# Order of VectorE's and ScalarE's work at the ends of four quarters in a fused mixing and feed-forward kernel

## The diff under test

Three edits of order and one of a count. ScalarE's exponentials for the quarter after next move from behind the second to behind the fourth routed copy of the second group. The first quarter's absorption comes after 9 units of three iterations instead of 8; the number of units stays 16. VectorE adds tile 4 before it mixes tiles 2 and 3 of the next quarter, in each of the first three quarters (so far not in quarter 1), and adds tile 5 right behind these, before the first steps of the quarter after next and before the splitting of `down_w`. In the last quarter the mixings of tiles 5 to 7, the eight subtractions that give the low parts of the activations, and the routing weights come in another order.

```diff
--- before.py
+++ after.py
@@ -28,7 +28,7 @@
 UNROLL = 3
 UNITS = (SINK - 2) // UNROLL
 assert SINK == 2 + UNROLL * UNITS
-ABSORB = (8, 6, 8, 8)
+ABSORB = (9, 6, 8, 8)
 INV_TAU = 10.0
 RMS_EPS = 1.1920929e-07
 LN_EPS = 1e-05
@@ -999,7 +999,7 @@
                         act.wait_ge(sh_rd, n + 1)
                         nc.scalar.activation(rts[:, t % 2, :], RB[:, :], ACT.Copy,
                                              scale=rw[:, g, j:j + 1]).then_inc(rt_ok, 1)
-                        if prepares and (g, j) == (1, 1):
+                        if prepares and (g, j) == (1, 3):
                             sink_logits(q + 2)
                             sink_kernel(q + 2)
                         if j == 1:
@@ -1388,14 +1388,15 @@
                         if t == 0:
                             routing(q, 0)
                 else:
-                    mixing(q, GT + 1, par)
                     split_low(0, 0)()
-                    mixing(q, GT + 2, par, None, split_low(0, 1))
+                    mixing(q, GT + 1, par, None, split_low(0, 1))
                     split_low(0, 2)()
-                    mixing(q, GT + 3, par, None, split_low(0, 3))
                     routing(q, 0)
-                    for c in range(GT, IC):
-                        split_low(0, c)()
+                    mixing(q, GT + 2, par, None, split_low(0, 3))
+                    split_low(0, 4)()
+                    mixing(q, GT + 3, par, None, split_low(0, 5))
+                    split_low(0, 6)()
+                    split_low(0, 7)()
                 add_routed(q, 0)
                 if more:
                     softmaxes(q + 1)
@@ -1424,13 +1425,11 @@
                     last(q + 1)
                     ahead(0)
                     ahead(1)
-                if q == 1:
+                add_routed(q, GT)
+                if more:
                     ahead(2)
                     ahead(3)
-                add_routed(q, GT)
-                if more and q != 1:
-                    ahead(2)
-                    ahead(3)
+                add_routed(q, GT + 1)
                 if prepares:
                     first_logits(q + 2)
                     first_sums(q + 2)
@@ -1438,7 +1437,6 @@
                 if q == NQ - 2:
                     for c in range(IC // 2):
                         split_down(c)
-                add_routed(q, GT + 1)
                 if q == NQ - 2:
                     for c in range(IC // 2, IC):
                         split_down(c)
```

## The computation

```python
# layer 0, n = 4 streams of C = 128
h = einsum('bct,bcd->bdt', x, weights[condition])
h_norm = h * rsqrt(mean(h * h) + eps)
H_res = sinkhorn_log(h_norm @ W_res.T + H_res_base)     # 50 iterations, 4 x 4 for each row
H_pre = softmax(h_norm @ W_pre.T + H_pre_base)
H_post = softmax(h_norm @ W_post.T + H_post_base)
H_res = (1 - g) * I + g * H_res
y = einsum('btnc,btn->btc', h_streams, H_pre) @ W_branch
x1 = x + einsum('btij,btjc->btic', H_res, h_streams) + einsum('btc,btn->btnc', y, H_post)
# layer 1
c = x1 @ w_eff.T                                        # quantised weight + LoRA
shared = (relu(c @ up_w) ** 2) @ down_w
routed = ((c @ fc1_w @ expert_w) * sum(top2(c @ gate_w))) @ fc2_w
out = x1 + layernorm(shared + routed) * gamma + beta
```

## Where the time went without the edit

| | value |
|---|---|
| time, median of 3 runs | 773.81 us (773.72 to 774.16) |
| the profiled execution's own time | 778.54 us |
| its span | 776.8 us |
| TensorE busy | 710.9 us (92%) |
| VectorE busy | 629.9 us (81%) |
| ScalarE busy | 303.7 us (39%) |
| GpSimd busy | 351.9 us (45%) |
| chain that ended last | VectorE 53%, issue 22%, TensorE 17%, GpSimd 4% |

### One profiled run, no edit

How to read it: one execution, slowest core, us unless ns; L and a number is a source line. 1 busy time by engine, 2 the same in 40 slices (tenths; PEclk the granted TensorE clock), 3 DMA queues, 4 the chain that set the end, 5 groups by cost and what they waited for, 6 DMA issues and landing times.

```text
span 776.8 us, 11489 instructions
## 1 busy us (share of the span) xinstructions
PE 710.9 (92%) x2874; PEld 488.3 (63%) x2874; DVE 629.9 (81%) x3181; ACT 303.7 (39%) x600; POOL 351.9 (45%) x442
## 2 busy tenths in 40 slices
PE   5898998987999999399999997999999989799994
PEld 3883456887765675157656764575577646687783
DVE  7899978998998999969999999699999995602300
ACT  2262334522413571045224822562444136326522
POOL 4113328211707944058368732690895243035725
PEclk9998988997999999789999998999999989999998
DMA  7430007332000022012000110120002002000001
GB/s 217 162 93 18 0 1 284 96 111 81 0 1 14 29 88 89 0 42 68 1 14 28 39 30 0 42 69 0 14 28 69 14 28 68 1 15 14 28 4 51
DMA packets 22491, 37.92 MB, mean 49 GB/s; under 512 B 4233, under 2 KB 5385, under 8 KB 22433
## 3 DMA queue, kind: packets, MB, share of 16 engines
q1 hardware_dynamic: 22432, 37.25, 14.8%
HBM read 28.86 MB, written 8.39 MB: 48 GB/s over the span
## 4 chain that ended last, share of the span: by engine, by line
DVE 53%; issue 22%; PE 17%; POOL 4%; ACT 1%; DVEq 1%; DMA 0%; POOLq 0%
DVE x L1239 16%; PE sb L558 9%; DVE uv L1266 5%; DVE uv L1271 5%; DVE red L1270 4%; DVE red L1264 4%; DVE kt L1262 4%; DVE kt L1268 4%; PE rb L558 4%; PE ub L558 4%; DVE lz L1212 1%; DVE z L1347 1%; POOL x L448 1%; POOL z L454 1%; POOL xpre L429 1%
## 5 line engine op out<-in xcount | busy, mean ns | idle before, releaser
L558 PE MATMUL sb<-dn,rT 128*128 128x512 f32 x384 | 177.9, 606 | 7.7 <-DVE z L1347 7.7
L1239 DVE SCALAR_TENSOR_TENSOR x<-h,coef,x 128x128 f32<-128x128 f32 x464 | 157.0, 391 | 8.6 <-issue 8.3
L387 POOL TENSOR_TENSOR held<-none 128x1 f32<-128x1 f32 x64 | 15.0, 234 | 248.2 <-ACT junk L946 209.2
L558 PEld LDWEIGHTS sb<-dn,rT 128*128 128x128 f32 x384 | 72.0, 193 | 80.5 <-issue 69.3
L1347 DVE SCALAR_TENSOR_TENSOR z<-sb,rts 128x512 f32<-128x512 f32 x32 | 21.3, 667 | 73.5 <-issue 73.4
L558 PE MATMUL ub<-x1T_hi,w_hi 128*128 128x512 f32 x256 | 75.0, 415 | 2.5 <-ACT sel L969 1.5
L1271 DVE RECIPROCAL uv<-red 128x16 f32<-128x16 f32 (+1 forms) x356 | 71.9, 239 | 1.6 <-DVE red L1270 0.2
L1266 DVE RECIPROCAL uv<-red 128x16 f32<-128x16 f32 (+1 forms) x356 | 71.7, 239 | 0.0
L1262 DVE TENSOR_TENSOR kt<-kb,uv 128x64 f32<-128x64 f32 (+1 forms) x356 | 65.9, 222 | 5.3 <-DVE uv L1271 2.7
L558 PE MATMUL ub<-x1T_hi,w_lo 128*128 128x512 f32 x256 | 69.6, 394 | 0.0
L558 PE MATMUL ub<-x1T_lo,w_hi 128*128 128x512 f32 x256 | 68.9, 391 | 0.0
(11 more groups left out here) (215 smaller groups left out, 1385.8 us busy)
## 6 DMA issues: line engine op xcount, KB each, us to landing
xin<-in_x_dram SPq DMA_DIRECT2D x48, 256.0 KB, 2.9
x<-in_x_dram SPq DMA_DIRECT2D x32, 256.0 KB, 2.7
out_dram<-x SPq DMA_DIRECT2D x32, 256.0 KB, 2.0
dn<-in_L_ffn_up_w_dram SPq DMA_DIRECT2D x1, 2048.0 KB, 10.9
dn<-in_L_ffn_down_w_dram SPq DMA_DIRECT2D x1, 2048.0 KB, 10.3
h<-in_L_cond_weight_dram SPq DMA_DIRECT2D x1, 1024.0 KB, 9.0
z<-in_L_ffn_fc_w_dram SPq DMA_DIRECT2D x2, 512.0 KB, 8.6
rT<-in_L_cond_weights_dram SPq DMA_DIRECT2D x4, 64.0 KB, 5.2
```

Source lines behind the costliest of these rows:

```text
L558: return nc.tensor.matmul(o, lhsT=l, rhs=r, start=start, stop=stop)
L1239: v.scalar_tensor_tensor(xs, src, c, xs, ALU.mult, ALU.add).then_inc(mix, 1)
```

## Expected

VectorE was taken as the engine the chain runs through, TensorE trailing closely. Gains of 5 + 10 + 2.5 = 17.5 us off 773.8 gave 756.3 us, predicted as 756, range 750 to 763.

## Timing with the edit

New time over old: 0.9882, so faster.

The changed kernel takes 764.99 us (median of 4 runs, 763.38 to 765.63) against 773.81 us before: ratio 0.9882, 95% interval 0.9865 to 0.9899, so 8.8 us faster. Measured again later, beside 13 runs of the kernel before on another occasion, it took 766.69 us (766.11 to 767.27, 4 runs) against 778.34 us (773.29 to 780.08): ratio 0.9854, interval 0.981 to 0.9899, so 11.7 us. The changed kernel stayed within 4 us in all eight runs. The kernel before did not: its first four runs, 773.72 to 774.16 us, were near the low end of what it does.

The account below looks back on a forecast made before the run.

Parts of the forecast that it names:

- the absorption: First quarter's Sinkhorn: one unit of about 5 us moves into VectorE's 5.77 us wait for ScalarE, giving 5 us.
- the handovers of quarters 0 and 1: Ends of quarters 0 and 1: VectorE's 13.5 us idle time comes back, less 3.6 us for GpSimd, net 10 us.
- the last quarter: Handover of quarter 2 and last quarter: fewer subtractions before the second addition and earlier routing weights give 2.5 us.
- The slower path that it feared: Three handovers: VectorE stands in row sums awaiting exponentials, GpSimd doubles mixings; 6 us lost each, about 780 us; slower 0.04.
- The charge for GpSimd: Handovers of quarters 0 and 1: GpSimd's finish of tile 4 falls into a mixing, costing 1.8 us each, 3.6 in all.

## Afterwards

### Why the prediction was wrong in size and right in direction

The forecast was 756 us, range 750 to 763, faster with 0.93. The kernel got faster, to 765 us: a gain of 8.8 us (11.7 us in a second comparison) where 17.5 us had been summed. The sum was 5 us for the absorption, 10 us for the handovers of quarters 0 and 1, 2.5 us for the last quarter. All three terms were too large: alone, the absorption gave 3.0 us and the last quarter 0.2 us, which is within the noise, and the traces show 7.5 us in the two handovers. The handovers and the last quarter missed by 2.5 us each, the absorption by 2.

**The main cause of the gain** is the new order at the ends of quarters 0 and 1, of the exponentials together with the additions. With that order alone the kernel took 767.7 us beside 776.7 us for the kernel before, 9.0 of the up to 11.7 us. (The additions at the end of quarter 2 are part of that edit; from the first addition of quarter 2 to the first of quarter 3 it takes 139.1 us before and 139.3 with it, so nothing of the gain lies there.) In the kernel before, ScalarE's exponentials stood ahead of the third and fourth routed copies and waited for VectorE's mixings; TensorE, with one bank for the routed product, waited 12.54 us for a copy and finished the last shared product late, and VectorE stood idle 7.24 and 6.23 us before the last addition of the quarter. In the changed kernel that idle time is gone: from the addition of tile 6 to that of tile 7 it takes 0.56 us instead of 7.88 in quarter 0, and 0.56 instead of 6.87 in quarter 1. With the exponentials alone put back behind the second copy, TensorE waits 13.12 us again and the kernel takes 774.2 us instead of 766.7, so moving the additions alone does not bring the gain; whether moving the exponentials alone would was not run. This step of the forecast was right. It expected the last shared product about 15 us and 7 us earlier; counted from the new scales it starts 12.9 us and 6.2 us earlier. The slower path that it feared, VectorE held up in its row sums by the later exponentials, did not come: in quarter 0 it waits 0.15 us there.

**The charge for GpSimd was right in size, and in quarter 1 by another way.** The forecast took off 1.8 us in each of two handovers, as GpSimd's finish of tile 4 now runs beside a mixing. From the new scales to the addition of tile 6 it takes 41.83 us in quarter 0 and 41.84 in quarter 1, before 40.01 and 40.00. In quarter 0 it is the mixing: beside GpSimd's work 16 steps take 6.08 us instead of 4.29, VectorE's timeline of the changed kernel:

```profile
309.07 4.02 DVE L1239 SCALAR_TENSOR_TENSOR x<-h,coef,x 128x128 f32<-128x128 f32 x15
...
314.29 6.08 DVE L1239 SCALAR_TENSOR_TENSOR x<-h,coef,x 128x128 f32<-128x128 f32 x16
```

and GpSimd's:

```profile
312.50 2.77 POOL L454 TENSOR_TENSOR z<-z,gammab 128x512 f32<-128x512 f32 x1 [0.93 <-ACT z L953]
315.41 1.40 POOL L457 TENSOR_TENSOR x<-x,z 128x512 f32<-128x512 f32 x1
```

The product with gamma takes 2.77 us there and 1.27 us where VectorE does small Sinkhorn steps. In quarter 1 the same mixing keeps its 4.29 us. GpSimd's finish comes later, at 464.15 us, and what it slows are the two instructions of 192 columns that begin the logits of the quarter after next, 1.10 and 1.40 us long instead of 0.35 and 0.36. VectorE's timeline of the changed kernel and, below, of the kernel before:

```profile
458.46 4.29 DVE L1239 SCALAR_TENSOR_TENSOR x<-h,coef,x 128x128 f32<-128x128 f32 x16
...
464.56 1.10 DVE L1156 TENSOR_TENSOR lg<-sel,rms 128x192 f32<-128x192 f32 x1
465.69 1.40 DVE L1157 TENSOR_TENSOR lg<-lg,base 128x192 f32<-128x192 f32 x1
```

```profile
475.61 0.35 DVE L1156 TENSOR_TENSOR lg<-sel,rms 128x192 f32<-128x192 f32 x1
476.00 0.36 DVE L1157 TENSOR_TENSOR lg<-lg,base 128x192 f32<-128x192 f32 x1
```

That the second charge has the forecast's size is chance. The Trainium skill, "SBUF — State Buffer", section "Who interferes with whom", says that a VectorE instruction with two inputs in SBUF contends with a GpSimd instruction that reads SBUF; the trace agrees, with both sides slower in quarter 0 and VectorE alone in quarter 1, where the product with gamma takes 1.30 us.

**The handovers gave less than 10 us mainly because a new wait came.** The forecast took all of VectorE's idle time as gain, less GpSimd's charge, and put no wait in its place. In the changed kernel TensorE begins the next quarter's activations at 331.51 us, 7.1 us ahead of VectorE's last addition at 338.56; before it began at 350.60, with that addition at 350.87. But ScalarE cannot clear their banks: its program has the layer-norm squares and the normalising of tiles 6 and 7 first, and those of tile 7 need the last addition. ScalarE's timeline of the changed kernel:

```profile
338.68 0.20 ACT L944 ACTIVATE nmean<-zsum 128x1 f32<-128x1 f32 x1 [6.48 <-DVE z L1347]
...
343.01 0.81 ACT L953 ACTIVATE z<-z,lnr 128x512 f32<-128x512 f32 x1 [0.87 <-POOL lnr L445]
343.73 0.58 ACT L962 ACTIVATE rT<-ub 128x512 f32<-128x512 f32 x1
```

TensorE waits 6.28 us for that copy, comes back at the lower clock (four matmuls in 2.07 us, later in 1.08), the gate logits are late, and VectorE waits 2.78 us for them. From the last addition of quarter 0 to the routing weights it takes 15.6 to 17.2 us in three traces, before 14.3 to 14.4; in quarter 1 the new wait is smaller (TensorE 2.0 us, VectorE 1.1 in the same trace). Over the whole handover, to the first addition of the next quarter, 3.9 us are left in quarter 0 (mean 90.1 to 86.2) and 3.6 us in quarter 1 (89.1 to 85.5): 7.5 us instead of 10. Some 0.5 us of the difference is the reading: in the trace that the forecast used VectorE's idle times are 7.24 and 6.23 us, in four traces with the old order 6.99 and 5.95 on average. That this wait could be removed by another order on ScalarE was not tried.

**The step that failed most plainly in its reasoning is the absorption: 5 us forecast, about 3 measured.** The forecast read VectorE's 5.77 us wait for ScalarE from one trace and fitted a unit of 5 us into it. The wait is not a constant. While the weights are folded, TensorE's granted clock in the window 100 to 110 us was 0.73 and 0.78 in two traces of the kernel before, and 1.00 in two other traces with the same program up to that point; ScalarE comes free at about 117.1 and 117.9 us in the first two and at 113.8 and 114.0 in the others. VectorE then waits 5.77 and 5.86 us, or 1.78 and 1.86. With 9 units VectorE itself is the late one: it arrives at 116.4 to 117.5 us, and ScalarE waits for it 2.12 us in the changed kernel and 3.39 us in the kernel with this edit alone. The first logits of quarter 1 come at 184.9 and 185.1 us in the changed kernel, against 190.6 and 191.4 us with 8 units where the clock was low: about 6 us earlier. Where the clock was 1.00 they come at 186.6 and 186.8 us with 8 units, so the changed kernel is 1.4 to 1.9 us ahead, and the trace with this edit alone, at 187.0 us, is not ahead at all. Part of what the moved unit frees is lost behind it: in the first mixings VectorE waits 1.3 us more for a copy by ScalarE. Alone, the edit took the kernel to 773.7 us from 776.7. The Trainium skill, "TensorE: Matmul & The Clock Gate", Part 1, says that the throttled clock is the default and that activity releases it; no run here shows why equal programs were granted a different clock in this stretch.

**The last quarter: 2.5 us forecast, none seen in the time.** With this edit alone the kernel took 776.6 us beside 776.7. The forecast counted TensorE's waits for an addition and for the routing weights. But the first shared product of quarter 3 also needs all eight low parts of the activations, and these end with the mixings, which wait for tile 5 of the input, which is loaded when tile 6 is stored, behind the last addition of quarter 2. That chain hardly moved: from that addition to the last subtraction's end it takes 31.1 us before and 30.4 after. TensorE begins the shared product 2.1 us sooner after that addition (30.53 us instead of 32.64), but it has waited 2.17 us before it, and in the stretch 658 to 662 us the granted clock is 0.59. TensorE's timeline of the kernel before:

```profile
670.36 1.28 PE L558 MATMUL rb<-w_hi,x1T_hi 128*128 128x512 f32 x4 [3.89 <-DVE glo L1332]
671.44 1.91 PE L558 MATMUL rb<-w_lo,x1T_hi 128*128 128x512 f32 x4
...
674.78 0.40 PE L558 MATMUL sb<-dn_hi,r_hi 128*128 128x512 f32 x1
```

of the changed kernel:

```profile
657.81 0.47 PE L558 MATMUL sb<-dn_hi,r_hi 128*128 128x512 f32 x1 [2.17 <-DVE r_lo L1363]
...
659.34 0.63 PE L558 MATMUL sb<-dn_hi,r_lo 128*128 128x512 f32 x1
```

and of the changed kernel with the exponentials put back, whose last quarter is the same program:

```profile
666.74 0.47 PE L558 MATMUL sb<-dn_hi,r_hi 128*128 128x512 f32 x1 [2.07 <-DVE r_lo L1363]
...
669.13 0.39 PE L558 MATMUL sb<-dn_lo,r_hi 128*128 128x512 f32 x1
```

In the changed kernel the product takes 7.4 us to its addition instead of 5.7. In the kernel before the low clock fell on the routed product in front of it, so of the earlier start only 0.3 to 0.4 us are left: from the last addition of quarter 2 to the first of quarter 3 it takes 38.0 us in both traces of the changed kernel and 38.4 in both of the kernel before. In the third of these timelines the clock stayed at 1.00 after a wait of 2.07 us, the product took 5.8 us, and the same stretch took 36.5 us, 1.9 us less than before. So the new order frees about 2 us there, and in three of the four traces that have it the low clock takes them back; with this edit alone, where the wait is 3.58 us, it takes even more (38.95 us).

**The sum.** By the traces 3.9 + 3.6 + 0.4 = 7.9 us came from the handovers and the last quarter, and 3.0 us from the absorption by its own measurement: 10.9 us, between the two comparisons, 8.8 and 11.7 us. The three parts measured alone add up to 9.0 + 3.0 + 0.2 = 12.2 us. Other stretches, with the same program, differ by up to 2 us from trace to trace, so a closer account is not possible.

### What to carry to other kernels

A wait seen in one trace is a sample: before work is moved into it, look at what ends it in a second trace, above all where the engine that ends it follows TensorE at a changing clock. When an instruction of one engine's queue waits for a slow partner, what stands behind it waits too; here one block of exponentials held a copy, the copy a bank, the bank TensorE. And when such a queue is opened, the next in-order block takes over, so the gain is the idle time of the bounding engine less what the next block holds back, not the head start of the freed engine. A stretch that starts earlier by giving TensorE a wait in front of it can lose the gain again to the lower clock.

### What the runs showed of the hardware

The same program on one core took between 771.5 and 780.6 us in 25 runs, 1.2% apart. Part of it is the granted clock in a stretch in which TensorE was busy throughout, with some 30 matmuls of 8 columns among wide ones: over the 10 us from 100 us on it was 0.73 and 0.78 in some executions and 1.00 in others, worth 3.5 to 4 us where ScalarE follows it. In the traces it stands at its lower level, half, for 6.8 us of the stretch or not at all; in two traces of the changed kernel it does so for 3.4 us (0.83 over the 10 us), and ScalarE comes free at about 114 us all the same. After a wait of TensorE of about 2 us in the last quarter the clock fell to the lower level for 3.4 us in two executions and did not fall in a third with the same program there, worth 1.5 us. What decides it no run here shows.

The kernel with the new order spread less (765.7 to 768.8 us with the order alone, 766.1 to 767.3 with everything), but in four runs each, and the first four runs of the kernel before also lay within 0.5 us. Whether the spread is smaller because the kernel has fewer long waits of TensorE was not tested.

An instruction of VectorE that fell beside GpSimd's 128x512 instructions took nearly four times its length: 1.40 us instead of 0.36.
